# Attention loop of a two-layer transformer kernel: key tiles taken one at a time instead of in pairs

**Profiler page.** One profiled execution on the slowest core, in us unless ns is written; L12 is line 12 of the kernel. 1 busy time (PEld: TensorE's weight loads), 2 busy tenths in 40 slices (PEclk: granted clock), 3 DMA queues, 4 the chain that ended last, 5 costly groups with the idle time before them and its releaser, 6 DMA issues. The chain is left out here.

```text
span 8483.9 us, 57844 instructions; the slowest of 8 cores (8391.5 to 8483.9 us)
## 1 busy us (share of the span) xinstructions
PE 4607.5 (54%) x19720; PEld 1644.7 (19%) x19720; DVE 3366.2 (40%) x5122; ACT 2003.1 (24%) x2400; POOL 68.2 (1%) x110
## 2 busy tenths in 40 slices
PE   3445553599465556554334455435994555665533
PEld 1011111244131113111111111112432111221101
DVE  4544336333632223233446544354455222333234
ACT  0123341000014431443101233420000333224421
POOL 0000000000000000000000000000000000000000
PEclk8566666688577777877566666767996777778865
DMA  2000000111010001002030000001111000000021
GB/s 61 5 0 0 0 0 0 31 30 20 10 16 0 0 0 16 0 0 37 8 92 10 0 0 0 0 0 26 35 21 18 8 0 0 14 2 0 0 40 45
DMA packets 66636, 116.88 MB, mean 14 GB/s; under 512 B 15258, under 2 KB 21660, under 8 KB 66352
## 3 DMA queue, kind: packets, MB, share of 16 engines
q0 software_dynamic: 42656, 77.21, 5.6%
q1 hardware_dynamic: 23696, 35.98, 1.3%
HBM read 173.60 MB, written 16.78 MB: 22 GB/s over the span
## 5 line engine op out<-in xcount | busy, mean ns | idle before, releaser
L726 ACT ACTIVATE pool<-ps,ev 128x1024 bf16<-128x1024 f32 x1408 | 1491.8, 1111 | 839.8 <-PE ps L703 839.8
L595 DVE RECIPROCAL rows<-ps 1x1024 bf16<-1x1024 f32 x128 | 839.1, 6555 | 1509.7 <-PE ps L674 1509.3
L674 PE MATMUL ps<-pool 128*65 128x512 bf16 x3328 | 1115.5, 463 | 230.6 <-DVE pool L639 111.4
L703 PE MATMUL ps<-pool 64*128 64x512 bf16 x3328 | 642.2, 467 | 714.1 <-ACT pool L726 592.8
L1212 PE MATMUL ps<-pool 128*128 128x512 bf16 x4096 | 983.2, 409 | 37.0 <-DMA pool<-L_ffn_expert_w 37.0
L1224 DVE SCALAR_TENSOR_TENSOR xres<-ps,s,xres 128x512 f32<-128x512 f32 x512 | 384.3, 751 | 634.3 <-PE ps L1212 634.3
L1212 PEld LDWEIGHTS ps<-pool 128*128 128x128 bf16 x4096 | 423.7, 103 | 595.8 <-issue 352.4
L603 PE MATMUL ps<-rows,ones_bf 1*64 1x512 bf16 x128 | 76.8, 600 | 838.7 <-DVE rows L595 838.7
L674 PEld LDWEIGHTS ps<-pool 128*65 128x65 bf16 x3328 | 342.5, 127 | 959.3 <-issue 860.6
L316 PE MATMUL ps<-id_bf,sbf 128*128 128x128 bf16 x1024 | 126.9, 302 | 637.5 <-DVE sbf L282 431.2
L736 DVE TENSOR_TENSOR ps<-ps,caus 128x128 f32<-128x128 f32 x512 | 123.3, 286 | 675.1 <-PE ps L703 674.8
(11 more groups left out here) (268 smaller groups left out, 4072.3 us busy)
## 6 DMA issues: line engine op xcount, KB each, us to landing
pool<-L_ffn_expert_w POOLq DMA_DIRECT2D x16, 2048.0 KB, 14.7
xres<-x SPq DMA_DIRECT2D x2, 8192.0 KB, 37.0
out<-xres SPq DMA_DIRECT2D x2, 8192.0 KB, 28.1
pool<-L_attn_W_qkv POOLq DMA_DIRECT2D x48, 256.0 KB, 4.0
pool<-L_attn_W_o POOLq DMA_DIRECT2D x4, 1024.0 KB, 8.7
pool<-L_attn_W_out POOLq DMA_DIRECT2D x16, 256.0 KB, 4.0
pool<-L_ffn_Wq POOLq DMA_DIRECT2D x2, 2048.0 KB, 17.1
pool<-L_ffn_Wk POOLq DMA_DIRECT2D x2, 2048.0 KB, 29.1
```

Source lines behind the costliest of these rows:

```text
L595: return e.reciprocal(dst, srcp)
L674: e.matmul(B.bank(cbnk, p0=0, p1=65), v_slice(hp, kt, head), B.pl("attn", sset + (b0 + kt % 2) * 512, 512), start=first, stop=last),
L703: pp1=pp1, b0=b0: e.matmul(B.bank(b0 + kt % 2), kt_slice(hp, kt, head), B.pl("qt", (hp % 4) * 512, 512, p0=pp0, p1=pp1), start=True, stop= ...
L726: lambda e, b0=b0, sset=sset: e.activation(B.pl("attn", sset + b0 * 512, 1024), B.psum_t.ap()[:, b0 * 512:(b0 + 2) * 512], AF.Exp, bias=fm ...
```

**Starting point.**

| what | value |
| --- | --- |
| time, median of 4 runs | 8639.73 us (8396.64 to 8691.54) |
| time of the profiled execution | 8485.46 us |
| its span, slowest core | 8483.9 us |
| TensorE matmul busy | 4607.5 us (54%) |
| VectorE busy | 3366.2 us (40%) |
| ScalarE busy | 2003.1 us (24%) |
| exponentials of 128x1024 (L726) | 1408, 1491.8 us busy |
| score matmuls (L703), context matmuls (L674) | 3328 each, 642.2 and 1115.5 us busy |
| reciprocal of the epilogue (L595) | 128, 839.1 us busy |
| mean granted TensorE clock of that core | 0.717 of full speed |

**Reference program.**

```python
scores = jnp.einsum('bqhd,bkhd->bhqk', Q, K) / math.sqrt(D_K)
scores = jnp.where(causal, scores, -jnp.inf)      # layer 0 only
attn = jax.nn.softmax(scores, axis=-1)
out = jnp.einsum('bhqk,bkhd->bqhd', attn, V).reshape(Bx, Sx, N_HEADS * D_K)
return out @ W_o
```

**Modification.** The loop goes by single key tiles. Banks 0 and 1 (A and B) belong to even tiles, 2 and 3 to odd ones, and so do the `attn` slots, of which there are now four in all instead of eight. One exponential of 128x1024 covers both heads of one tile instead of two tiles of one head. The scores of tile `kt` wait for the exponential of `kt-2`; the exponential of `kt` waits for the context matmuls of `kt-2`. The first part of a deferred epilogue is issued before the scores of tile 0 (it was after the scores of the first pair), its last matmul after the scores of tile 1. The amount of arithmetic is the same.

```diff
+            def emit_ctx(kt, hp=hp, p=p, prevp=prevp, ktmax=ktmax):
+                for head, cbnk in (("A", 4), ("B", 5)):
+                    slot = 2 * (kt % 2) + (0 if head == "A" else 1)
+                    wctx = [f"{p}_expg{kt}"]
+                    if kt == 0 and prevp:
                         wctx += [f"{prevp}_evA", f"{prevp}_cpB2"]
...
-            for pi in range(npair):
-                kts = (2 * pi, 2 * pi + 1)
-                if pi == 1 and pending[0] is not None:
+            for kt in range(ktmax):
+                bA = 2 * (kt % 2)
+                bB = bA + 1
+                if kt == 0 and pending[0] is not None:
                     emit_epi1(pending[0])
...
-                            else:
-                                wsc = [f"{p}_expgB{pi-1}"]
...
+                    if hi == 0:
+                        if kt >= 2:
+                            wsc = [f"{p}_expg{kt-2}"]
...
-                    expw = [f"{p}_scq{head}{pi}",
-                            f"{tag}a{qb}w{wavebase}_negc"]
-                    if pi >= 2:
-                        expw.append(f"{p}_ctxq{pi-2}")
...
+                expw = [f"{p}_scq{kt}", f"{tag}a{qb}w{wavebase}_negc"]
+                if kt >= 2:
+                    expw.append(f"{p}_ctxq{kt-2}")
...
+                if not straddle:
+                    em.op("scalar",
+                          lambda e, bA=bA: e.activation(
+                              B.pl("attn", bA * 512, 1024),
+                              B.psum_t.ap()[:, bA * 512:(bA + 2) * 512],
+                              AF.Exp, bias=fm_col(ev, negcol), scale=1.0),
+                          inc=f"{p}_expg{kt}", waits=tuple(expw))
...
-                if pi == 1 and pending[0] is not None:
+                if kt == 1 and pending[0] is not None:
                     emit_epi2(pending[0])
                     pending[0] = None
-                if pi >= 1:
-                    emit_ctx(pi - 1)
-            emit_ctx(npair - 1)
+                if kt >= 1:
+                    emit_ctx(kt - 1)
+            emit_ctx(ktmax - 1)
```

More of the change, by code:

```diff
@@ L475, in emit_wave @@
                     if hp >= 4:
-                        ws.append(f"{pname(qb, hp-1)}_expgB{npair-1}")
+                        ws.append(f"{pname(qb, hp-1)}_expg{ktmax-1}")
                     elif qb > 0:
-                        ws.append(f"{pname(qb-1, n_hp-1)}_expgB"
-                                  f"{ktmax_f(qb-1)//2-1}")
+                        ws.append(f"{pname(qb-1, n_hp-1)}_expg"
+                                  f"{ktmax_f(qb-1)-1}")
                 qt_emit(em, p, tuple(ws), qb, hp)
@@ L590, in emit_epi1 @@
             p = pname(qb, hp)
-            ctxe = f"{p}_ctxq{ktmax//2-1}"
+            ctxe = f"{p}_ctxq{ktmax-1}"
             def _recip(e, dst, srcp):
@@ L659, in emit_attn_core @@
                 (pname(qb - 1, n_hp - 1) if qb > 0 else None)
-            prev_npair = (npair if hp > 0 else ktmax_f(qb - 1) // 2) \
+            prev_ktmax = (ktmax if hp > 0 else ktmax_f(qb - 1)) \
                 if prevp else 0
-            def emit_ctx(pi, hp=hp, p=p, prevp=prevp, ktmax=ktmax):
-                kts = (2 * pi, 2 * pi + 1)
[L664 to L667, removed]
-                        wctx += [f"{prevp}_evA", f"{prevp}_cpB2"]
[L669 to L682, removed]
@@ L684, in emit_attn_core @@
-            for pi in range(npair):
-                kts = (2 * pi, 2 * pi + 1)
-                if pi == 1 and pending[0] is not None:
-                    emit_epi1(pending[0])
[L688 to L698, removed]
-                            else:
-                                wsc = [f"{p}_expgB{pi-1}"]
[L701 to L715, removed]
-                    expw = [f"{p}_scq{head}{pi}",
-                            f"{tag}a{qb}w{wavebase}_negc"]
-                    if pi >= 2:
-                        expw.append(f"{p}_ctxq{pi-2}")
[L720 to L724, removed]
-                        em.op("scalar",
[L726 to L775, removed]
-                if pi == 1 and pending[0] is not None:
@@ new lines, in emit_ctx @@
+            def emit_ctx(kt, hp=hp, p=p, prevp=prevp, ktmax=ktmax):
+                first, last = (kt == 0), (kt == ktmax - 1)
+                for head, cbnk in (("A", 4), ("B", 5)):
+                    slot = 2 * (kt % 2) + (0 if head == "A" else 1)
+                    wctx = [f"{p}_expg{kt}"]
+                    if kt == 0 and prevp:
+                        wctx += [f"{prevp}_evA", f"{prevp}_cpB2"]
+                    em.op("tensor",
+                          lambda e, kt=kt, hp=hp, head=head, cbnk=cbnk,
+                          slot=slot, first=first, last=last: e.matmul(
+                              B.bank(cbnk, p0=0, p1=65),
+                              v_slice(hp, kt, head),
+                              B.pl("attn", slot * 512, 512),
+                              start=first, stop=last),
+                          inc=(f"{p}_ctxq{kt}" if head == "B" else None),
+                          waits=tuple(wctx) if head == "A" else ())
@@ new lines, in emit_attn_core @@
+            for kt in range(ktmax):
+                bA = 2 * (kt % 2)
+                bB = bA + 1
+                if kt == 0 and pending[0] is not None:
+                    emit_epi1(pending[0])
+                for hi, (head, pp0, pp1, bnk) in enumerate(
+                        (("A", 0, 64, bA), ("B", 64, 128, bB))):
+                    wsc = []
+                    if hi == 0:
+                        if kt >= 2:
+                            wsc = [f"{p}_expg{kt-2}"]
+                        else:
+                            wsc = [f"{p}_qtev"]
+                            if hp in (0, 4):
+                                wsc.append(f"{pname(qb, min(hp + 3, n_hp - 1))}_qtev")
+                            if prevp:
+                                wsc.append(
+                                    f"{prevp}_expg{prev_ktmax - 2 + kt}")
+                    em.op("tensor",
+                          lambda e, kt=kt, hp=hp, head=head, pp0=pp0,
+                          pp1=pp1, bnk=bnk: e.matmul(
+                              B.bank(bnk), kt_slice(hp, kt, head),
+                              B.pl("qt", (hp % 4) * 512, 512,
+                                   p0=pp0, p1=pp1),
+                              start=True, stop=True,
+                              tile_position=(pp0, 0)),
+                          inc=(f"{p}_scq{kt}" if hi == 1 else None),
+                          waits=tuple(wsc))
+                if kt == ktmax - 1 and em.mode == "count":
+                    em.mark[f"{p}_scl"] = em.mark[f"{p}_scq{kt}"]
+                rel = (kt - 4 * qb) if causal else -1
+                straddle = causal and rel >= 0
+                expw = [f"{p}_scq{kt}", f"{tag}a{qb}w{wavebase}_negc"]
+                if kt >= 2:
+                    expw.append(f"{p}_ctxq{kt-2}")
+                elif prevp:
+                    expw.append(f"{prevp}_ctxq{prev_ktmax - 2 + kt}")
+                if not straddle:
[5 more added lines that the diff above has]
+                          inc=f"{p}_expg{kt}", waits=tuple(expw))
+                else:
+                    for hi2, bnk in enumerate((bA, bB)):
+                        em.op("vector",
+                              lambda e, bnk=bnk, rel=rel: e.tensor_tensor(
+                                  B.bank(bnk, c0=rel * 128, w=128),
+                                  B.bank(bnk, c0=rel * 128, w=128),
+                                  B.caus.ap()[:], ALU.add),
+                              inc=(f"{p}_msk{kt}" if hi2 == 1 else None),
+                              waits=(f"{p}_scq{kt}",) if hi2 == 0 else ())
+                    msw = [f"{p}_msk{kt}"] + expw[1:]
+                    if rel > 0:
+                        for hi2, bnk in enumerate((bA, bB)):
+                            em.op("vector",
+                                  lambda e, bnk=bnk, rel=rel: e.memset(
+                                      B.pl("attn", bnk * 512, rel * 128),
+                                      0.0),
+                                  inc=f"{p}_ms{kt}",
+                                  waits=tuple(msw) if hi2 == 0 else ())
+                    expw2 = [f"{p}_msk{kt}"] + expw[1:] + \
+                        ([f"{p}_ms{kt}"] if rel > 0 else [])
+                    c0 = max(rel, 0) * 128
+                    for hi2, bnk in enumerate((bA, bB)):
+                        em.op("scalar",
+                              lambda e, bnk=bnk, c0=c0: e.activation(
+                                  B.pl("attn", bnk * 512 + c0, 512 - c0),
+                                  B.bank(bnk, c0=c0, w=512 - c0),
+                                  AF.Exp, bias=fm_col(ev, negcol),
+                                  scale=1.0),
+                              inc=(f"{p}_expg{kt}" if hi2 == 1 else None),
+                              waits=tuple(expw2) if hi2 == 0 else ())
```

(1 more changed line is left out.)

**Effect.** New time over old: 0.9735, so faster.

| | before | after |
| --- | --- | --- |
| time, median | 8417.19 us, 10 runs (8387.51 to 8691.54) | 8287.55 us, 7 runs (8178.21 to 8441.96) |
| ratio | 1 | 0.9735, 95% interval 0.9713 to 0.9757 |
| profiled execution, core 7: span | 8391.5 us | 8144.7 us |
| core 7, head pairs of the attention, summed | 3583.1 us | 3351.3 us |
| core 7, everything else | 4808.4 us | 4793.3 us |

The change makes the kernel 2.65% faster, 223 us of 8417.

What follows compares the result with a forecast made beforehand. ScalarE's 1.06 us per tile was taken to bound the attention loop. Layer 1's 190 us (48 x 2.3 + 16 x 5.1) and layer 0's 40, less losses, made about 200 us saved: 8430 us, range 8200 to 8620.

Steps and rivals of the forecast that it cites:

- the bound, and the tile: Attention loop: next scores run under the current exponential, so it nears ScalarE's 1.06 us per tile; 1.15 taken, saving 0.32.
- a deferred head pair of layer 1: Layer-1 head pair that also runs the previous one's epilogue: gains 12 x 0.32 - 2.3 + 1.3 - 0.5 = 2.3 us, 48 times.
- two tiles of stock less: Seam between head pairs: four slots allow two tiles of exponentials before the first context matmul, not four; costs 2.3 us.
- one tile's context less: Seam between head pairs: the next exponential starts after one tile's context at low clock instead of two; returns 1.3 us.
- tiles at the lower clock level: After the seam between head pairs: tiles run before TensorE's clock rises lose about 0.5 us.
- An undeferred head pair: Layer-1 head pair without a deferred epilogue: all 16 tiles save 0.32 us each, 5.1 us in all, 16 times.
- the seam's return: Between head pairs: two tiles at 1.15 us come back, as four slots leave two tiles of exponentials done instead of four.
- the causal layer: Layer 0, with short loops and masking: estimated to save only 40 us.
- the starting point: Whole kernel: forecast of 8430 us after a saving of about 200 us, with the time it is taken from not named.
- case for slower: Attention loop: TensorE stays at lower clock, some 1.8 us per tile against 1.48, adding about 450 us, 9,090; slower given 0.10.
- the saving: Whole kernel: 190 us in layer 1 and 40 in layer 0, with something lost, so about 200 us expected.
- clock and queues: Whole kernel: something of the summed gains will be lost to these, leaving about 200 us.

**Why the prediction was right in its mechanism and wrong in its time.**

**The main cause.** In the attention loop TensorE makes the scores of a tile of 128 keys, ScalarE their exponentials, and TensorE the context from these. Scores of the next key tile may now run while ScalarE still works on the tile before; in the old loop they waited for both exponentials of the pair, and ScalarE then waited for them. Two tiles fell from 2.95 to 2.28 us. Two runs show that this wait is the cause. With the scores of the changed kernel made to wait for the immediately preceding exponential, and nothing else altered, the kernel took 9355.07 us, 1.106 of the kernel before; a part of that is TensorE's clock, but where the clock stood at the higher level a tile still took 1.74 us against 1.14. With the old pairwise kernel changed only so that each head's scores wait for that head's own exponentials, it took 8059.29 us, a ratio of 0.953, against 0.9735 for the change.

**Right: the bound, and the tile.** The prediction said that the loop would near ScalarE's time per tile, since scores would run under the exponential, and put a tile at 1.15 us; 1.14 was measured. ScalarE's pause per two tiles fell from 0.83 to 0.15 us.

**Right in kind, over in size: a deferred head pair of layer 1.** This is one whose loop of 16 tiles also runs the epilogue of the head pair before it (48 of 64); the stretch where it does so is the seam. A gain of 2.3 us was forecast, 1.79 measured (32.70 to 30.91). In the trace the last twelve tiles won 3.4 us where 12 x 0.32 = 3.84 was put: the last tiles have no next scores to hide, so signal, context and reciprocal follow in series as before (2.97 us for the last two tiles, before 2.96). The seam lost 1.8 us up to the exponential of the fifth tile, where 2.3 (two tiles of stock less) - 1.3 (one tile's context less) + 0.5 (tiles at the lower clock level) = 1.5 was put; the two tiles run at that level took 1.54 us each where 1.15 was put, so the 0.5 was 0.8. An undeferred head pair gained 4.34 us, not 5.1. For layer 1 that makes 155 us (48 x 1.79 + 16 x 4.34), not 190.

**Right: the seam's return, and its reason.** The prediction said that stock for two tiles instead of four must be paid for at every deferred seam. With all eight slots, and the epilogue and the first context matmuls placed as in the old loop, so that four tiles are in stock again, the deferred head pairs of layer 1 took 30.02 us and the head pairs together 81.5 us less. With the epilogue alone moved back and still four slots nothing came of it there (30.93 us). So the stock is shown to be the reason, though not the slots by themselves, and about a quarter of what the loop could have won went back at the seam: the head pairs gained 232 us and with the stock kept 313.

**Under in size: the causal layer.** It was put at 40 us as an estimate without a sum and gave 76: 53 in its 16 undeferred head pairs and 24 in the 48 deferred ones. Of the 76, the first query block, which is diagonal only, gave 12 (an undeferred head pair fell from 12.88 to 9.50 us), and that was the order of the epilogue: issued first, the reciprocal stands ahead of the next head pair's masks in VectorE's queue. With the epilogue moved back, the head pairs of this block took 17 us more in sum (an undeferred one 11.03 us, a deferred one 19.88 against 18.96), 5 more than in the kernel before. The other 64 came in the later blocks; why they gave more than 40 stays open.

**Wrong: the starting point.** This is the step that failed. "I predict 8430 us" fits 8639.73 us, the median of the four runs at hand, less 210; the prediction does not name what it subtracts from, but its case for slower, 9,090 with 450 added, starts at 8640 too. Ten runs of the kernel before have a median of 8417.19 us, and against that 8430 is no gain. By the ratio the changed kernel stands at 0.9735 x 8417.19 = 8194 us, 6 us below the range of 8200 to 8620, though the median over all its runs, 8287.55, lies inside. The durations in the sum all came from an execution of 8485.46 us, and the fastest of the four had taken 8396.64; the saving belonged to one of these, which gives about 8190 to 8280, and the range should have lain as much lower.

**Right by luck in part: the saving.** The terms sum to 230 us, about 200 was said, and 223 us were measured (0.0265 x 8417.19). But layer 1 was put 35 us too high and layer 0 36 too low, and the two misses cancel. The 30 us taken off for clock and queues were not lost: the head pairs gained 232 us, and the rest of the kernel took 15 us less as well.

**The case for slower did not come about.** It was that TensorE might stay at its lower level; the granted clock of a deferred head pair was 0.78 after and 0.79 before on this core. That the danger was real shows in the run with scores held back by one exponential more, where it was 0.50 in 45 of 48 deferred head pairs of layer 1 and a tile took 1.97 us.

**What to carry to other kernels.**

When two engines hand a tile back and forth, look at what the wait for a free buffer covers: one wait for the last reader of a whole buffer set makes them take turns even though enough buffers are there, and a wait per buffer can be worth more than a new tiling (0.953 against 0.9735 here). Count what stands in stock when the loop runs into a serial piece: here a stock of two tiles instead of four cost 0.89 us in each deferred head pair of layer 1, and nothing in the undeferred ones (21.12 against 21.11). And take a saving off the execution whose rows it was worked out from, not off a median of runs that lie over 3% apart.

**What the runs showed of the hardware that was not expected.**

The scores of the two heads use different halves of the array's rows and overlap: issued A, B they took 0.39 us for two at the higher clock level (they start within 0.01 us of each other), while two context matmuls of as many columns, which use all rows, took 0.59. The change did not bring this about: in the old order four took 0.61 us, and four context matmuls 1.05. The Trainium skill, TensorEngine Tiling (Array Packing), Key Properties, says that tiles operate independently and can execute matmuls in parallel; these rows agree.

Two exponentials in a row take 2.12 us although one alone takes 1.11, so they overlap by 0.10 us, but only when the second is ready in time: with the scores held back by one exponential more, each stood alone at 1.11. The Trainium skill, ScalarE: Activation LUTs, What ACT_TABLE_LOAD costs, gives an overlap of about 93 ns for back-to-back instructions; this agrees. Start to start that is 1.01 us, and with the old loop's wait split by head four in a row took 4.18 us, so the 1.14 us per tile reached here is not yet ScalarE's floor.

One wait moved TensorE's clock. With the scores waiting for the preceding exponential the engine repeated 1.6 us of matmuls and a pause of 0.36 us and was granted 0.50 over 45 of the 48 deferred head pairs of layer 1. In the changed kernel, with pauses of 0.36 us after every second tile, it began at the lower level after the reciprocal, rose when the context matmuls of three tiles were done, and was granted 0.78 in the mean. The first pattern is not barred from rising: in three head pairs it rose midway and went on at the higher level with pauses of 0.81 us (granted 0.72 to 0.76). Why it rose in these and not in the others was not tried.
